# Inverse softmax sums spread over partitions by VectorE transposes and device memory, in place of transposes on TensorE

### What is the reference?

```python
attn = jax.nn.softmax(scores, axis=-1)            # 16 prefix keys + keys of a 256-wide window
out = jnp.einsum('bhcqk,bhckd->bhcqd', attn, vcat)
...
h = _layernorm(x, axis=-1) * (1 + ca) + sa
x = x + ga * _L0_attn_ref(h, L0_attn_w_qkv, L0_attn_w_out)
h = _layernorm(x, axis=-1) * (1 + cb) + sb
x = x + gb * _L0_ffn_ref(h, ...)
```

### What was edited?

VectorE inverts the quad's eight sums into the first 8 of 32 columns and turns the 128 x 32 tile in 32 x 32 blocks. SyncE writes the four blocks' eight rows to a scratch tensor in device memory, waits until they have landed, and reads them back with four broadcasts, each row onto the 32 partitions of its head's channels. The normalization reads this tile (`rts`) in place of `tails`, and waits for its loads. TensorE's tail keeps only the transpose of the packed prefix probabilities, and ScalarE's eviction shrinks from 128 x 384 to 128 x 128. The tail's weight in `share_out` falls from 33 to 11, which can move atoms of dense work between slots. The four spreads of a step stand in SyncE's order among its other transfers.

```diff
--- before.py
+++ after.py
@@ -35,7 +35,7 @@
 
 
 def attention_weight(i):
-    return {0: 44, 1: 103 + (33 if i % 8 == 1 else 195), 2: 44, 3: 0}[i % 4]
+    return {0: 44, 1: 103 + (11 if i % 8 == 1 else 195), 2: 44, 3: 0}[i % 4]
 
 
 def share_out():
@@ -84,7 +84,7 @@
 TURN = {turn: n for n, turn in enumerate(TURNS)}
 PER_TURN = len(TURNS)
 
-CREDIT_T, CREDIT_O, CREDIT_RR, CREDIT_PV, CREDIT_SEL, CREDIT_PACK, CREDIT_ADD, CREDIT_G = 1, 1, 1, 1, 1, 1, 2, 16
+CREDIT_T, CREDIT_O, CREDIT_RR, CREDIT_PV, CREDIT_SEL, CREDIT_PACK, CREDIT_ADD, CREDIT_G, CREDIT_IN = 1, 1, 1, 1, 1, 1, 2, 16, 16
 LN_DVE, LN_POOL = 8, 12
 
 
@@ -156,11 +156,13 @@
         probs = sb("probs", [P, HEADS, KEPT])
         ppack = sb("ppack", [P, 8, PREFIX])
         pts = sb("pts", [P, HEADS, 3, P])
-        tails = sb("tails", [P, 3 * P])
+        tails = sb("tails", [P, P])
         negm = sb("negm", [P, 2, HEADS])
         sums = sb("sums", [P, 2, HEADS])
-        rinv = sb("rinv", [P, 8])
-        rrep = sb("rrep", [P, 8, DH])
+
+        rinv = sb("rinv", [P, 2, DH])
+        rinvt = sb("rinvt", [P, 2, DH])
+        rts = sb("rts", [P, 2, 2, P])
         ot = sb("ot", [P, 2, G, P])
         st = sb("st", [P, CH])
         relu = sb("relu", [P, 4, CH])
@@ -168,6 +170,7 @@
         gt = sb("gt", [M + 1, CH])
         cs = sb("cs", [P, 4, KD * NB])
 
+        scr_r = nc.dram_tensor("scr_r", (2, 8, P), F32)
         scr_g = nc.dram_tensor("scr_g", (NB, 2, D), F32)
 
         def bank(name):
@@ -192,6 +195,8 @@
         s_ready, m_ready, e_ready = sem("s_ready"), sem("m_ready"), sem("e_ready")
         pt_ready, pt_free, pts_ready, wrapped = sem("pt_ready"), sem("pt_free"), sem("pts_ready"), sem("wrapped")
         pack_done, rr_ready, pv_ready, o_ready = sem("pack_done"), sem("rr_ready"), sem("pv_ready"), sem("o_ready")
+        inverted, rr_out = sem("inverted"), sem("rr_out")
+        rts_in = [sem(f"rts_in{i}") for i in range(2)]
         add_done, relu_ready, acc_done = sem("add_done"), sem("relu_ready"), sem("acc_done")
         stored = [sem(f"stored{i}") for i in range(2)]
 
@@ -294,7 +299,7 @@
             pts[:, :, :, :].rearrange("p a b n -> p (a b n)")[:, 0:KD * D].rearrange("p (k n) -> p k n", k=KD),
         ]
         gate_rows = [tmp[0:NB, i, :] for i in range(2)]
-        SETUP_SILU, SETUP_MOD, SETUP_GATES, SETUP_DVE = 4, 6, 16, 22
+        SETUP_SILU, SETUP_MOD, SETUP_GATES, SETUP_DVE = 4, 6, 16, 23
         SETUP_PE = 6
         W_LOADS = 14
         CONST = 19
@@ -351,6 +356,17 @@
                 sp.dma_start(x2[:, i, :, :], x_rows[0:CH, :].rearrange("(t p) d -> p t d", p=P)).then_inc(res_loaded[i], 16)
             sp.wait_ge(scr_g_done, 32)
 
+            def spread_inverse(s, q):
+
+                turned, written = sp.to_reg(s.n(QUADS, q + 1 + CREDIT_RR)), sp.to_reg(s.n(64 * QUADS, 64 * q + 64))
+                sp.wait_ge(rr_ready, turned)
+                for b in range(4):
+                    sp.dma_start(scr_r[q % 2, :, b * DH:(b + 1) * DH], rinvt[b * DH:b * DH + 8, q % 2, :]).then_inc(rr_out, 16)
+                sp.wait_ge(rr_out, written)
+                for j in range(4):
+                    row = scr_r[q % 2, :, :].rearrange("(g j) t -> j g t", j=4)[j:j + 1, :, :]
+                    sp.dma_start(rts[j * DH:(j + 1) * DH, q % 2, :, :], row.to_broadcast([DH, 2, P])).then_inc(rts_in[q % 2], 16)
+
             def step(s):
                 def value(v):
                     return sp.to_reg(v)
@@ -375,6 +391,7 @@
                 sp.wait_ge(xn_ready, normalized)
                 sp.dma_start(xin[:, s.k, :, :], x_rows[bass.ds(rows2, CH), :].rearrange("(t p) d -> p t d", p=P)).then_inc(x_loaded[s.k], 16)
 
+                spread_inverse(s, 0)
                 if s.place() == 0:
                     sp.wait_ge(pv_ready, attended)
                     sp.wait_ge(dense_free[0], valued)
@@ -383,11 +400,15 @@
                         sp.dma_start(vp[r:r + PREFIX, h // 4:G:2, q:q + DH],
                                      vring[0:PREFIX, 0, :].rearrange("p (a n) -> p a n", a=2)[:, :, h * DH:(h + 1) * DH]).then_inc(vp_loaded, 16)
 
+                spread_inverse(s, 1)
                 sp.wait_ge(add_done, summed)
                 sp.dma_start(out_rows[bass.ds(rows_out, CH), :].rearrange("(t p) d -> p t d", p=P),
                              x2[:, s.k, :, :]).then_inc(stored[s.k], 16)
                 sp.wait_ge(stored[s.k], left)
                 sp.dma_start(x2[:, s.k, :, :], x_rows[bass.ds(rows0, CH), :].rearrange("(t p) d -> p t d", p=P)).then_inc(res_loaded[s.k], 16)
+                spread_inverse(s, 2)
+
+                spread_inverse(s, 3)
 
             run(sp, step)
             for i in range(2):
@@ -398,6 +419,8 @@
             for i in range(2):
                 sp.wait_ge(stored[i], 16 * (NC // 2 + 1))
             sp.wait_ge(keys_moved, 16 * NC)
+            for i in range(2):
+                sp.wait_ge(rts_in[i], 64 * (QUADS // 2) * NC + CREDIT_IN * i)
             sp.wait_ge(prefix_moved, 16 * NB)
             for i in range(2):
                 sp.wait_ge(x_loaded[i], 16 * (NC // 2 + 1))
@@ -571,8 +594,8 @@
 
                 turn = s.turn("P", m)
                 act.wait_ge(pt_ready, turn + 1)
-                act.wait_ge(o_ready, s.n(QUADS, m + CREDIT_O))
-                act.activation(tails[:, :], pt_bank[:, 0:3 * P], ACT.Copy).then_inc(pt_free, 1)
+                act.wait_ge(pv_ready, s.n(QUADS, m + CREDIT_PV))
+                act.activation(tails[:, :], pt_bank[:, 0:P], ACT.Copy).then_inc(pt_free, 1)
 
             def job(s, name):
                 if name in ("T1a", "T1b", "T2a", "T2b"):
@@ -724,8 +747,10 @@
 
             dve.wait_ge(w_loaded, 16 * W_LOADS)
             dve.wait_ge(wqkv_loaded, 16)
-            chained(dve.memset(rrep[:, :, :], 1.0))
-            for i, (s_, v) in enumerate(((pt_free, CREDIT_T), (o_ready, CREDIT_O), (rr_ready, CREDIT_RR), (pv_ready, CREDIT_PV))):
+            chained(dve.memset(rts[:, :, :, :], 1.0))
+            chained(dve.memset(rinv[:, :, :], 0.0))
+            for i, (s_, v) in enumerate(((pt_free, CREDIT_T), (o_ready, CREDIT_O), (rr_ready, CREDIT_RR), (pv_ready, CREDIT_PV),
+                                        (rts_in[1], CREDIT_IN))):
                 dve.memset(sums[:, 0, i:i + 1], 0.0).then_inc(s_, v)
             assert n[0] == SETUP_DVE
             dve.wait_ge(gates_loaded, CREDIT_G)
@@ -764,17 +789,18 @@
             def inverse(s, q):
                 tile, h = divmod(8 * q, HEADS)
                 dve.wait_ge(e_ready, s.n(SLOTS, 8 * q + 8))
-                dve.wait_ge(pt_ready, s.turn("P", q) + 1)
-                dve.reciprocal(rinv[:, :], sums[:, tile, h:h + 8]).then_inc(rr_ready, 1)
-                dve.wait_ge(rr_ready, s.n(2 * QUADS, 2 * q + 1 + CREDIT_RR))
-                dve.tensor_copy(rrep[:, :, :], rinv[:, :].unsqueeze(2).to_broadcast([P, 8, DH])).then_inc(rr_ready, 1)
+                dve.reciprocal(rinv[:, q % 2, 0:8], sums[:, tile, h:h + 8]).then_inc(inverted, 1)
+                wait_apart(dve, (inverted, s.n(QUADS, q + 1)))
+                dve.transpose(rinvt[:, q % 2, :], rinv[:, q % 2, :]).then_inc(rr_ready, 1)
 
             def normalize(s, m):
 
                 tile, half = (1, 1) if m == 0 else divmod(m - 1, 2)
+                dve.wait_ge(rts_in[(m + 1) % 2], s.n(64 * (QUADS // 2), 64 * ((m + 1) // 2)) + CREDIT_IN * ((m + 1) % 2))
                 dve.wait_ge(pv_ready, s.n(QUADS, m + 1 + CREDIT_PV))
                 dve.tensor_tensor(ot[:, tile, 2 * half:2 * half + 2, :].rearrange("p g n -> p (g n)"),
-                                  pv_bank[:, half * 2 * P:(half + 1) * 2 * P], tails[:, P:3 * P], ALU.mult).then_inc(o_ready, 1)
+                                  pv_bank[:, half * 2 * P:(half + 1) * 2 * P],
+                                  rts[:, (m + 1) % 2, :, :].rearrange("p g n -> p (g n)"), ALU.mult).then_inc(o_ready, 1)
 
             def gated(i, bk, which, par, free):
                 dve.tensor_tensor(tmp[:, i % 2:i % 2 + 1, :], bk[:, :].rearrange("p (a n) -> p a n", a=1),
@@ -992,13 +1018,9 @@
 
             def tail(s, m):
 
-                pe.wait_ge(rr_ready, s.n(2 * QUADS, 2 * m + CREDIT_RR))
                 pe.wait_ge(pack_done, s.n(QUADS, m + CREDIT_PACK))
                 pe.wait_ge(pt_free, s.turn("P", m) + CREDIT_T)
-                pe.transpose(pt_bank[:, 0:P], ppack[:, :, :].rearrange("p h k -> p (h k)"), ident[:, :])
-                for g in range(2):
-                    ins = pe.transpose(pt_bank[:, (1 + g) * P:(2 + g) * P],
-                                       rrep[:, 4 * g:4 * g + 4, :].rearrange("p h d -> p (h d)"), ident[:, :])
+                ins = pe.transpose(pt_bank[:, 0:P], ppack[:, :, :].rearrange("p h k -> p (h k)"), ident[:, :])
                 ins.then_inc(pt_ready, 1)
 
             def values(s, m):
```

### Where does the old version spend its time?

How to read it: one execution, slowest core, us unless ns; L and a number is a source line. 1 busy time by engine, 2 the same in 40 slices (tenths; PEclk the granted TensorE clock), 3 DMA queues, 4 the chain that set the end, 5 groups by cost and what they waited for, 6 DMA issues and landing times.

```text
span 3995.2 us, 128731 instructions
## 1 busy us (share of the span) xinstructions
PE 3745.4 (94%) x45177; PEld 2455.0 (61%) x45177; DVE 2342.6 (59%) x7641; ACT 2432.2 (61%) x6842; POOL 1466.9 (37%) x4039
## 2 busy tenths in 40 slices
PE   8999999999999999999999999999999999999997
PEld 6666656666666666656656666666666666566664
DVE  4655655565565665656656555655656655565564
ACT  2666656666666666666666566665666666566564
POOL 3343433333333333333433333333333334334342
PEclk9999999999999999999999999999999999999998
DMA  4111111101111111101011111111111011111110
GB/s 148 44 33 34 44 40 34 45 34 34 51 34 34 38 34 45 37 31 44 34 40 44 34 34 50 34 34 45 33 40 44 31 37 34 43 41 34 34 44 22
DMA packets 103441, 162.03 MB, mean 41 GB/s; under 512 B 14081, under 2 KB 46849, under 8 KB 102738
## 3 DMA queue, kind: packets, MB, share of 16 engines
q1 hardware_dynamic: 102738, 153.05, 11.3%
HBM read 84.31 MB, written 34.64 MB: 30 GB/s over the span
## 4 chain that ended last, share of the span: by engine, by line
PE 80%; issue 9%; DVE 6%; ACT 4%; DVEq 0%; POOL 0%; ACTq 0%; DMA 0%; POOLq 0%; SPq 0%
PE d_bank L906 15%; PE d_bank L910 12%; PE pt_bank L990 11%; PE d_bank L914 11%; PE s_bank L938 9%; PE pv_bank L1019 8%; PE d_bank L917 3%; PE d_bank L924 3%; PE d_bank L899 3%; PE pv_bank L1022 2%; ACT probs L549 2%; DVE acc L789 2%; PE pt_bank L1000 1%; PE pt_bank L998 1%; ACT h2t L527 1%
## 5 line engine op out<-in xcount | busy, mean ns | idle before, releaser
L612 ACT ACTIVATE pts<-pt_bank 128x512 f32<-128x512 f32 (+1 forms) x1024 | 595.3, 581 | 1248.6 <-PE pt_bank L990 1226.3
L906 PE MATMUL d_bank<-ht,wqkv 128*128 128x256 f32 x4160 | 1047.6, 385 | 71.2 <-ACT qt L537 69.9
L549 ACT ACTIVATE probs<-probs,negm 128x272 f32<-128x272 f32 (+1 forms) x2050 | 1035.7, 507 | 38.7 <-DVE negm L756 37.0
L482 POOL TENSOR_SCALAR_AFFINE_SELECT pts<-pts 128x256 f32<-128x256 f32 x896 | 366.0, 408 | 1874.4 <-ACT pts L612 1874.4
L906 PEld LDWEIGHTS d_bank<-ht,wqkv 128*128 128x128 f32 x4160 | 741.8, 191 | 291.6 <-issue 122.4
L738 DVE COPY_PREDICATED s_bank<-beyond,s_bank 128x512 f32<-128x512 int8 x448 | 311.8, 696 | 954.5 <-PE s_bank L938 954.1
L756 DVE CUSTOM_DVE_ANT_0 probs<-s_bank,mask_none 128x272 f32<-128x272 f32 x1664 | 684.1, 434 | 78.7 <-issue 21.8
L990 PE MATMUL pt_bank<-ident,probs 128*128 128x128 f32 x3968 | 624.2, 279 | 75.7 <-ACT probs L549 42.3
L990 PEld LDWEIGHTS pt_bank<-ident,probs 128*128 128x128 f32 x3968 | 460.5, 141 | 359.1 <-issue 295.7
L484 POOL TENSOR_SCALAR_AFFINE_SELECT pts<-pts 128x256 f32<-128x256 f32 x1024 | 433.5, 423 | 282.0 <-ACT pts L612 282.0
L910 PE MATMUL d_bank<-wqkv,ht 128*128 128x512 f32 x1032 | 524.8, 611 | 0.8
(11 more groups left out here) (100 smaller groups left out, 3800.8 us busy)
## 6 DMA issues: line engine op xcount, KB each, us to landing
xin<-in_x SPq DMA_DIRECT2D x66, 512.0 KB, 4.4
x<-in_x SPq DMA_DIRECT2D x66, 512.0 KB, 3.6
out<-x SPq DMA_DIRECT2D x66, 512.0 KB, 2.8
kw<-kw SPq DMA_DIRECT2D x64, 512.0 KB, 3.5
gab<-scr_g SPq DMA_DIRECT2D x8, 512.0 KB, 4.9
wqkv<-in_w_qkv_t SPq DMA_DIRECT2D x1, 3072.0 KB, 19.5
wo<-in_wmod SPq DMA_DIRECT2D x1, 1024.0 KB, 5.7
x<-in_wmod SPq DMA_DIRECT2D x1, 1024.0 KB, 7.8
```

Source lines behind the costliest of these rows:

```text
L482: pool.affine_select(out=pair[:, :, FAR, :], in_=pair[:, :, DIAG, :], compare_op=ALU.is_ge, fill=0.0, base=-1, pattern=[[0, 2], [-1, P]], ...
L549: act.activation(probs[:, h, lo:KEPT], probs[:, h, lo:KEPT], ACT.Exp, scale=-1.0, bias=negm[:, tile, h:h + 1], accum_out=sums[:, tile, h:h ...
L612: act.activation(pts[:, h:h + 2, lo:3, :], pt_bank[:, :].rearrange("p (a b n) -> p a b n", a=2, b=2)[:, :, lo - 1:2, :], ACT.Copy).then_in ...
L906: return pe.matmul(bk[:, gi * CH:(gi + 1) * CH], wqkv[:, k, col:col + P], ht[:, par, k, :], start=k == 0, stop=k == KD - 1)
```

### How long did it take before?

| | before |
|---|---|
| time, median of 3 runs | 3996.33 us (3994.99 to 4005.92) |
| time of the profiled execution | 3997.03 us |
| span of the profiled execution | 3995.2 us |
| granted TensorE clock, mean | 0.991 |
| TensorE matmul (PE) busy | 3745.4 us, 94% |
| TensorE weight load (PEld) busy | 2455.0 us, 61% |
| VectorE (DVE) busy | 2342.6 us, 59% |
| ScalarE (ACT) busy | 2432.2 us, 61% |
| GpSimd (POOL) busy | 1466.9 us, 37% |
| share of the chain that ended last | PE 80%, issue 9%, DVE 6%, ACT 4% |

### Faster or slower?

The kernel now needs 2.4% more time.

The kernel became slower: 4094.66 us (median of 4 runs, 4091.44 to 4096.11) against 3998.35 us before (median of 4 runs); the ratio is 1.0237, with a 95% interval of 1.0219 to 1.0255. The span of the profiled execution is 4094.1 us at a mean granted clock of 0.994, against 0.991 before, so the clock took no part.

A forecast was written before the change was run, and what follows sets the result against it. It took TensorE, busy 94% of the span, as the bound; 60 us from tails and perhaps 5 us from shorter waits, nothing for dense work or device memory, gave 3933 us, range 3908 to 3968, faster 0.86.

The forecast's parts named there:

- 60 us for two transposes fewer: TensorE's 257 tails: each gives back at least 0.22 us and at most 0.31 us, 57 to 80 us; 60 us taken.
- The lower bound: TensorE's tails: at least 0.22 us saved in each, from transposes spaced 0.11 us apart; 57 us in all.
- The 5 us that it added for shorter waits: VectorE's 294 ns copy and about two thirds of the elements of ScalarE's 491 ns eviction go, trimming short waits: perhaps 5 us.
- Its two gains: 60 us from TensorE's shorter tails and perhaps 5 us from short waits on VectorE and ScalarE.
- the other order of the dense work: Dense work among the slots: shared out a little differently, counted as nothing.
- about 8 us for the way through device memory: Inverse to normalization: store 2.8 us, broadcast under 4.9 us, so about 8 us fit in the 15.6 us ahead of use.
- The strongest way to the other side that was named: SyncE's queue late, VectorE stalls at the normalization, TensorE behind it: 2 us a step, about 4060 us; slower given 0.09.

### Why was the prediction wrong?

The main cause of the loss is a number that looks like bookkeeping. The program deals the pieces of the dense matmuls (atoms) to the 32 slots of a step by estimated weights, and the estimated weight of the tail that lost two of its three transposes was lowered from 33 to 11. That moved three atoms, and jobs of VectorE and GpSimd tied to one of them, into earlier slots. With that number left at 33 and everything else of the change in place, the kernel took 3939.96 us, 1.4% less than before; with that number alone changed in the old kernel, it took 4160.87 us, 4.1% more. Putting only the jobs of the layer norms back into their old slots took 94 us of the loss away.

1. The prediction took 60 us for two transposes fewer in each of 257 tails, 0.22 us a tail by the spacing of transposes in the timeline. That was right: with the weight left at 33 the change gave 59 us (3998.78 - 3939.96), and the scores came 0.20 us behind a tail's start where it had been 0.42 us. The lower bound, from spacing start to start, is near what came; the summed busy time of the copies, 98.7 us, counts the overlap with their neighbours. The 5 us that it added for shorter waits do not show: TensorE's time without work was 251.4 us (3931.2 - 3679.8) in that run and 249.8 us before. Its two gains taken from 3996 us give 3931 us, not the 3933 us that it states, a slip that changes nothing.

2. It took nothing, and gave no reason, for the other order of the dense work ("shared out a little differently"). This is the step that failed: the term is +155 us (4094.66 - 3939.96), 2.6 times the gain. It could have been read from the program, without a run, that the end of the out projection moves by two slots, and that two jobs of the layer norms thereby fall between the row maxima of one group of four heads, which the next scores wait for. What that costs had to be measured.

3. Of the 155 us, half or more follow from the layer norms' jobs, which are placed by the end of the out projection: its last atom and these jobs, moved alone, took the kernel from 3939.96 to 4019.21 us (79 us), and with the norms' jobs alone put back into their old slots, the changed kernel fell from 4094.66 to 4000.74 us (94 us). VectorE's timeline shows the mechanism: the second norm's normalization, 2.0 us, and the first norm's statistics stand between the four maxima of one group, which takes 6.9 us where it took 4.9 us before, and the scores that wait for the group come late; the scores' waits for maxima went from 59.8 us in 66 waits to 142.4 us in 195, and back to 63.4 us with the jobs put back. VectorE was busy for 57% of the span all the while. The normalization takes 2.0 us only where an addition of GpSimd to the residual runs beside it, as in every step of the changed kernel; before, and with the jobs put back, it takes 1.1 us and none runs beside it; how much of the loss is this longer time, and how much the mere place, was not separated.

4. The rest are two places where TensorE now meets a bank that ScalarE hasn't emptied. The first atom of the feed-forward's first product, moved alone from slot 30 to 28, cost 42 us (3982.41 against 3939.96 us): it now comes right behind the value projection that used the bank before it. TensorE's timeline of the changed kernel shows it:

```profile
2049.03 1.02 PE L936 MATMUL d_bank<-wqkv,ht 128*128 128x512 f32 x2
2049.89 0.60 PE L925 MATMUL d_bank<-ident,xn 128*128 128x128 f32 x4
2050.87 0.70 PE L943 MATMUL d_bank<-h2t,win 128*128 128x256 f32 x2 [0.38 <-ACT vring L614]
2051.50 0.53 PE L964 MATMUL s_bank<-kw,qt 32*32 32x48 f32 x32
```

   Four transposes (L925) are all that stand between the last value atom (L936) and the waiting product (L943). The seventh atom of the second query projection, moved alone from slot 10 to 9, cost 18 us (3957.76 against 3939.96 us), with a wait of 21.1 us on record before the out projection. Some 16 us of the 155 come only when all three atoms are moved, and stay open.

5. It allowed about 8 us for the way through device memory, out of the 15.6 us between the making of an inverse and its use. It was shorter, some 6 us, and 256 of 257 normalizations did not wait for it; SyncE's wait for GpSimd's additions to the residual, which stands ahead of the third spread, was over in time. The strongest way to the other side that was named, SyncE's queue running late and VectorE stalling at the normalization, at 4060 us, did not happen. In a small way SyncE's order did cost something: with the weight left at 33, TensorE waited 8.8 us in 8 waits for the loads of the prefix values, which now stand behind a spread. The time came out slower by a mechanism that the prediction dismissed, not by the one that it named.

### What carries over to other kernels?

Where a kernel places its work by estimated weights, a weight is a part of the schedule: evaluate the placement before and after, list what moved, and look at each moved item for what it now stands behind (a bank still being emptied, a job between two others that someone waits for). Hold the placement fixed when you test a change of the work itself, and tune the placement in a separate step. VectorE, 57% busy, was the engine that TensorE waited for here, because its few long jobs fell into the same group of work.

### What was not expected of the hardware?

A wait can cost TensorE more than its idle record. With the feed-forward's atom moved alone, the record has 24.0 us of idle time at that place, and the kernel lost 42 us; of the two profiled executions the one with the move has 26.9 us more busy time (3679.8 to 3706.7 us) with the same instructions. In the timeline above the four transposes start at 2049.89, four in a row elsewhere take 0.44 us to the next start, and the product starts 0.98 us later: 0.54 us lost, 0.38 us of it recorded as idle. The other 0.16 us are in the record busy time: I take them to be the end of the last transpose, which nothing overlaps. The profile models the ends of matmuls, so this split into idle and busy is rough. The Trainium skill, page TensorE: Matmul & The Clock Gate, section Step-by-step: what each phase is for, says that the drain of one matmul overlaps the fill of the next in a stream and is paid by an isolated one; the 0.16 us here are of that kind.

Behind the wait more is lost. In the changed kernel the scores follow 1.61 us after the start of the transposes (2051.50). In the kernel with the weight at 33, which has no wait here, four transposes take 0.53 us up to the scores, and eight of the products take 1.73 us up to the next start, so two take 0.43 us:

```profile
2028.47 0.60 PE L925 MATMUL d_bank<-ident,xn 128*128 128x128 f32 x4
2029.00 0.79 PE L964 MATMUL s_bank<-kw,qt 32*32 32x304 f32 x32
...
2031.68 1.89 PE L943 MATMUL d_bank<-h2t,win 128*128 128x256 f32 x8
2033.41 0.60 PE L925 MATMUL d_bank<-ident,xn 128*128 128x128 f32 x4
```

That is 0.65 us more a step (1.61 - 0.96), 0.27 us of it not recorded as idle, and by this estimate 42 us in 64 steps. The medians of the move differ by 42 us, the two profiled executions by 52.6 us, so other places may have changed as well. Such hidden losses may also be why the changed kernel lost 514 transposes and only 14 us of busy time: it has about 250 waits more at the three places named above, and at 0.16 to 0.27 us each that would be 40 to 68 us. This is an estimate from one place, and the second move does not bear it out: 21.1 us recorded, 18 us lost.
